# A four-layer graph kernel on eight cores: one small weight load issued earlier, and three key transfers each issued when its part is written

## The chip, the cores and the metric

The kernel runs on the eight cores of one Trainium2 chip. Every core works on four graphs of its own and reads the same weights; the cores exchange nothing. The metric is the device time of one execution in microseconds, which the slowest core sets.

## The reference

Each of 32 graphs has x (256 nodes, 128 features) and a sparse weighted adjacency matrix adj (256 x 256). Four layers run in turn, each on the layer-normed, rectified x and each added to x:

```python
h = relu(layernorm(x)); x = x + L0(h, adj)   # gate*(adj @ (h@theta)*norm*norm) + (1-gate)*(h@W_h), elu
#   gate = sigmoid(h @ W_t + b_t)
h = relu(layernorm(x)); x = x + L1(h, adj)   # softplus(xn@W_self + (I - A_norm)@xn @ W_neigh)
h = relu(layernorm(x)); x = x + L2(h, adj)   # (eps*h + adj@h) @ W1 + b1, rmsnorm, silu, @ W2 + b2
h = relu(layernorm(x)); x = x + L3(h, adj)   # 8 heads: softmax(leaky(q_i + k_j + mask)) @ features
#   q = feat_proj @ q_w + q_b;  k = feat_proj @ k_w + k_b;  then @ fp_w + fp_b, sigmoid
```

## The kernel before

The rows of a graph (256) are two halves of 128 partitions. The program is written out by hand for each engine: one list of calls such as `project(0, 0)` or `scores(1, 0, 0)`, where the first number is the graph p. An engine works through its list in order and stops at a wait on a semaphore until another engine or a transfer has raised it. There is no scheduler: the lists alone set the order.

Loads come through two queues. SyncE (SP) issues `x_in` and `A` (the adjacency) of graphs 0 to 3, then the small vectors, then the large weights of the later layers. ScalarE (ACT) issues the four 64 KB weight matrices of the first layers and `b_t`, the 128 numbers added in the gate: `load_theta`, `load_w_h`, `load_w_t`, `load_b_t` all raise the semaphore `i_proj`, and `load_w_self` raises another. `b_t` lands in row 0 of `bt_pad`, which GpSimd (POOL) has set to zero before; the wait on `p_const` in `load_b_t` stands for that.

How layer 0 begins for graph 0: VectorE (DVE) takes the moments of `x_in`; ACT computes the reciprocal deviation (`log_var`, `rstd`, lines 546 and 550); DVE writes `xn` (L1078); TensorE (PE) transposes `A` (`adj_transpose`, L1642) and `xn` (`transpose0`, L1579); ACT writes the rectified transpose `ht` (`relu_ht0`, L554). Then `project(0, 0)` and `project(0, 1)` multiply `ht` by the three matrices in `w_proj` and add `b_t` by a matmul of `ones` with `bt_pad` (L1575):

```python
if r == 0:
    pe.wait_ge(i_proj, LOADED * 4)
    pe.wait_ge(columns_ready[p], C_0)
```

After more transposes and `prep_short`, `hop0(0)` multiplies the adjacency by the projected rows `y`. I call the moment at which it starts the start of hop 0; in the trace it is the group of eight matmuls ps_s<-y,AT. Among the calls of this stretch are `keep_warm`, matmuls of `ident` into an unused bank.

In layer 3 the scores of graph p are one matmul of `qk_cols` (queries and keys as columns) with `key_rows`. Each key is held as a sum of three bf16 parts. ACT writes part 0 (`logits_high`, L639, semaphore `columns_ready[p]` at C_QK), DVE the remainder (`logits_rest`, L1256), part 1 (`logits_mid`, L1261) and part 2 (`logits_low`, L1265); these three raise `qk_split[p]` to 1, 2 and 3. `keys(p)` in SP's list copies the three parts into three rows of `key_rows` with one 4 KB transfer each, and `scores(p, 0, 0)` on PE waits for all of them. After `keys(3)` SP's list holds only the stores of the results. Between the scores and the attention, DVE takes row minima (`row_minimum`, L1280, writes `S`) and the leaky slope (`leaky`, L1293), ACT the exponentials (`exp`, L678).

Of the kernel before, what the change touches and what calls it, by code (L numbers as in the profile page):

```python
# [14 lines left out]
def four_layer_gnn_kernel(nc, x, adj, theta, w_h, w_t, b_t, gamma, beta, w_self, w_neigh, epsilon,  # L15
# [34 lines left out]
    C_ADJ, C_0, C_1, C_ZH, C_Z, C_3, C_QK = range(1, 8)  # L50
# [5 lines left out]
    with ctx:  # L56
        def sb(name, shape, dt=fp32):
            return ctx.enter_context(nc.sbuf_tensor(name, shape, dt))
# [4 lines left out]
        def sem(name):  # L63
            return ctx.enter_context(nc.semaphore(name))

        def graph_sem(name):
            return [sem(f"{name}{p}") for p in range(GRAPHS)]
# [12 lines left out]
        bt_pad = sb("bt_pad", [P, D])  # L80
# [117 lines left out]
        p_const = sem("p_const")  # L198
# [20 lines left out]
        columns_ready = graph_sem("columns_ready")  # L219
# [21 lines left out]
        qk_split = graph_sem("qk_split")  # L241
# [20 lines left out]
        @block.sync  # L262
        def _(sp):
            def load(dst, src, semaphore):
                sp.dma_start(dst, src).then_inc(semaphore, LOADED)  # L265

            def row(vector):
                return vector.rearrange("(a n) -> a n", a=1)

            def load_graph(p):  # L270
                load(x_in[p][:, :, :], x_v[p], x_loaded[p])
                load(A[p][:, :, :], adj_v[p], adj_in[p])

            load_graph(0)
            load_graph(1)
            load_graph(2)
            load_graph(3)
            for k, vector in enumerate((gamma, beta)):
                load(short_rows[k:k + 1, :], row(vector), i_short)
            for k, vector in enumerate((q_w, k_w)):  # L280
                load(short_rows[2 + k:3 + k, :], vector.rearrange("d a -> a d"), i_short)
            load(short_rows[4:4 + HB, :], b1.rearrange("(b p) -> b p", p=P), i_short)
            load(short_rows[4 + HB:4 + 2 * HB, :], rms_w.rearrange("(b p) -> b p", p=P), i_short)
            load(short_rows[4 + 2 * HB:4 + 2 * HB + HEADS, :], fc_b.rearrange("(h e) -> h e", e=P), i_short)
            load(w_l1[:, D:2 * D], w_neigh, i_l1)
            load(w1_sb[:, :], w1, i_w1)
            load(rmsw_rows[:, :], row(rms_w).to_broadcast([P, HID]), i_w1)
            load(fc_sb, fc_w, i_heads)
            load(fp_sb[:, :, 0:D], fp_w.rearrange("(h e) d -> e h d", e=P), i_heads)
            load(fpb_rows[:, :], row(fp_b).to_broadcast([P, D]), i_heads)  # L290
            load(w2_sb[:, :, :], w2.rearrange("(b p) d -> p b d", p=P), i_mlp)
            load(b2_rows[:, :], row(b2).to_broadcast([P, D]), i_mlp)
            load(eps_col[:, :], epsilon.to_broadcast([P, 1]), i_scalars)
            load(qkb_sb[:, 0:1], row(q_b), i_scalars)
            load(qkb_sb[:, 1:2], row(k_b), i_scalars)

            def mark_rows(i):

                sp.wait_ge(p_pick, 1)
                sp.wait_ge(p_rows, i + 1)  # L300
                for h in range(HEADS):
                    load(key_rows[i][h:h + 2 * GROUP + 1:GROUP, h, :], ones_bf[:, :], keys_ready[i])

            def keys(p):

                sp.wait_ge(p_rows, p % 2 + 1)
                sp.wait_ge(qk_split[p], 3)
                if p >= 2:

                    sp.wait_ge(scored, 2 * UNITS * (p - 1))  # L310
                for part in range(3):
                    load(key_rows[p % 2][ROWS + part:ROWS + part + 1, :, :],
                         qk_cols[p][GROUP * part + HEADS:GROUP * part + 2 * HEADS, :], keys_ready[p])

            def store(p):
                sp.wait_ge(result_ready, p + 1)
                load(out_v[p], x_in[p][:, :, :], stored)

            for i in range(2):
                mark_rows(i)  # L320
            for p in range(GRAPHS):
                keys(p)
            for p in range(GRAPHS):
                store(p)
            sp.wait_ge(stored, LOADED * GRAPHS)

        @block.gpsimd
        def _(pool):
            def prep_const():
                pool.memset(bt_pad[:, :], 0.0)  # L330
                pool.memset(ident[:, :], 0.0).then_inc(p_const, 1)
                pool.memset(ones[:, :], 1.0)
                pool.memset(ones_bf[:, :], 1.0).then_inc(p_pick, 1)
                pool.wait_ge(p_const, 1)
                pool.affine_select(out=ident[:, :], in_=ident[:, :], compare_op=ALU.not_equal, fill=1.0,  # L335
                                   base=0, pattern=[[-1, P]], channel_multiplier=1).then_inc(p_const, 1)

# [84 lines left out]
            def normalise(p, u, j):  # L422
# [6 lines left out]
                last.then_inc(weights_ready, 1)  # L429

            prep_const()
            prep_rows(0)
            prep_zero()
# [69 lines left out]
        def _(act):  # L503
            def load_theta():
                act.dma_start(w_proj[:, 0:D], theta).then_inc(i_proj, LOADED)

            def load_w_h():
                act.dma_start(w_proj[:, D:2 * D], w_h).then_inc(i_proj, LOADED)

            def load_w_t():  # L510
                act.dma_start(w_proj[:, 2 * D:3 * D], w_t).then_inc(i_proj, LOADED)

            def load_b_t():
                act.wait_ge(p_const, 1)
                act.dma_start(bt_pad[0:1, :], b_t.rearrange("(a n) -> a n", a=1)).then_inc(i_proj, LOADED)

            def load_w_self():
                act.dma_start(w_self_sb[:, :], w_self).then_inc(i_l1, LOADED)

            def table_log_exp():  # L520
                act.preload_act_table_set("natural_log_exp_and_others")  # L521
# [4 lines left out]
            def adj_evac(p):  # L526

                act.wait_ge(turned[p], T_ADJ)
                for m in range(HALVES):
                    last = act.activation(AT[p][:, m, :], layer_banks[p][0][:, m * N:(m + 1) * N], ACT.Copy,  # L530
                                          accum_out=sums[p][:, R + m:R + m + 1])
                last.then_inc(columns_ready[p], 1)
# [9 lines left out]
            def log_var(p, norm):  # L542

                moments, guard = ((2, ln_guard), (8, ln_guard_sq), (10, ln_guard), (12, ln_guard))[norm]
                act.wait_ge(moments_ready[p], moments)
                act.activation(lv[p][:, :], mv[p][:, :, 1], ACT.Ln, bias=guard[:, 0:1]).then_inc(rstd_ready[p], 1)

            def rstd(p, norm):
                act.wait_ge(rstd_ready[p], 2 * norm + 1)
                act.activation(rs[p][:, :], lv[p][:, :], ACT.Exp, scale=-0.5).then_inc(rstd_ready[p], 1)  # L550
# [143 lines left out]
                act.activation(ZH[p][:, :, :], ZH[p][:, :, :], ACT.Sigmoid).then_inc(sigmoid_ready, 1)  # L694

            load_theta()
            table_log_exp()
            load_w_h()
            load_w_t()
            load_w_self()  # L700
            log_var(0, 0)
            rstd(0, 0)
            load_b_t()
            adj_evac(0)
            relu_ht0(0)
            degree_logs(0)
# [866 lines left out]
        def _(pe):  # L1573
# [14 lines left out]
            def keep_warm(count):  # L1588

                for _ in range(count):  # L1590
                    mm(ps_o[:, 0:P], ident[:, :], ident[:, :])
# [221 lines left out]
                last.then_inc(attended, 1)  # L1813


            pe.wait_ge(p_const, 2)
            keep_warm(1)
            keep_warm(1)
            keep_warm(1)
# [250 lines left out]
```

## Time and profile before

| | us |
|---|---|
| Median of three runs (lowest, highest) | 141.55 (141.18, 142.17) |
| The profiled execution, its own time | 141.37 |
| Its span on the slowest core, core 3 | 139.5 |
| Spans of all cores, 0 to 7 | 136.8, 138.5, 137.4, 139.5, 135.3, 137.1, 137.7, 138.7 |
| Busy on core 3: PE, DVE, ACT, POOL | 127.4, 114.2, 112.8, 81.6 |

The span runs from the first to the last instruction of a core; 1.9 us of the profiled execution lie outside that of core 3. Busy time is the time in which an engine had an instruction under way. PE matmuls overlap and their ends are modelled, so a busy PE may still be one that works below its speed.

### The profile page before, as it was taken

Reading aid. Unit: us, or ns where it says so; the run is one execution under the profiler, and the core shown is the slowest. Engines: PE = TensorE matmul, PEld = TensorE weight load, DVE = VectorE, ACT = ScalarE, POOL = GpSimd, SP = SyncE. Lnnn points to the kernel's source line nnn. Section 1 sums busy time; section 2 is a strip of 40 time slices with the busy share of each in tenths; the row PEclk is TensorE's granted clock in tenths of the full one; section 3 lists DMA queues with packets and bytes.
Section 4 is the critical chain, followed back from the end, with each engine's and each line's share of the span. In section 5 each row is a group of like instructions: output and inputs, shape, how many; then the busy total and the mean of one; then the engine's idle time right before and its main releaser. Section 6 shows DMA issues by size and latency. Waiting matters only on the chain.

```text
span 139.5 us, 3056 instructions; the slowest of 8 cores (135.3 to 139.5 us)
## 1 busy us (share of the span) xinstructions
PE 127.4 (91%) x895; PEld 112.6 (81%) x895; DVE 114.2 (82%) x496; ACT 112.8 (81%) x342; POOL 81.6 (58%) x125
## 2 busy tenths in 40 slices
PE   4759999999899999699899799998999999999990
PEld 4747778888799979588688798896889998999980
DVE  0472499999998799889999988998889988849842
ACT  3153799977779997698998989999998998998931
POOL 8920455065558227970294479799998988982000
PEclk9999999999999999999999999999999999999999
DMA  3898760000000000000000000000000000000013
GB/s 76 236 261 107 264 171 5 2 6 0 0 5 0 2 0 0 6 5 2 0 2 0 8 0 0 0 0 8 0 0 4 5 5 0 0 0 5 0 48 102
DMA packets 6765, 4.66 MB, mean 33 GB/s; under 512 B 697, under 2 KB 6366, under 8 KB 6750
## 3 DMA queue, kind: packets, MB, share of 16 engines
q1 hardware_dynamic: 6172, 4.22, 11.7%
q10 hardware_dynamic: 578, 0.26, 0.8%
q8 instruction: 7, 0.11, 0.3%
q14 instruction: 8, 0.07, 0.2%
HBM read 3.88 MB, written 0.52 MB: 32 GB/s over the span
## 4 chain that ended last, share of the span: by engine, by line
PE 54%; DVE 22%; DMA 10%; ACT 5%; issue 4%; SPq 3%; DVEq 0%
PE ps_o L1810 19%; PE ps_s L1575 10%; PE ps_x L1575 10%; PE ps_t L1794 5%; DMA bt_pad<-L_gnn_b_t_dram 4%; DMA key_rows<-qk_cols 4%; PE ps_x L1794 3%; PE ps_t L1575 3%; SPq L265 3%; DVE st L1065 2%; DMA x_in<-x_dram 2%; DVE S L1280 2%; DVE S L1293 2%; PE ps_o L1575 1%; DVE xn L1078 1%
## 5 line engine op out<-in xcount | busy, mean ns | idle before, releaser
L428 POOL TENSOR_SCALAR S<-S,rc 128x256 f32<-128x256 f32 x56 | 35.1, 642 | 12.4 <-DVE rc L1299 12.3
L1810 PE MATMUL ps_o<-G,ET 128*128 128x128 f32 x256 | 33.6, 276 | 0.0
L678 ACT ACTIVATE S<-S,nm 128x256 f32<-128x256 f32 x64 | 32.0, 504 | 1.5 <-DVE S L1293 1.5
L1810 PEld LDWEIGHTS ps_o<-G,ET 128*128 128x128 f32 x256 | 31.7, 192 | 0.9 <-issue 0.3
L1280 DVE CUSTOM_DVE_ANT_0 S<-ps_s,A 128x256 f32<-128x256 f32 x64 | 24.1, 418 | 2.4 <-issue 2.2
L1293 DVE SCALAR_TENSOR_TENSOR S<-S 128x1024 f32<-128x1024 f32 x16 | 19.4, 1212 | 0.0
L1575 PE MATMUL ps_s<-key_rows,qk_cols 128*128 128x512 bf16 x32 | 12.1, 384 | 2.6 <-DMA key_rows<-qk_cols 2.6
L1575 PE MATMUL ps_o<-ident 128*128 128x128 f32 x62 | 11.8, 324 | 1.8 <-POOL ident L335 1.8
L689 ACT ACTIVATE ET<-ps_t 128x512 f32<-128x512 f32 x20 | 11.8, 592 | 2.0 <-PE ps_t L1794 1.3
L678 ACT ACTIVATION_READ_ACCUMULATOR S<-S,nm 128x1 f32 x64 | 12.4, 194 | 0.0
L1575 PEld LDWEIGHTS ps_o<-ident 128*128 128x128 f32 x62 | 10.7, 236 | 2.1 <-POOL ident L335 1.8
L1794 PE MATMUL ps_t<-ident,S 128*128 128x128 f32 x80 | 12.0, 273 | 0.0
L1794 PEld LDWEIGHTS ps_t<-ident,S 128*128 128x128 f32 x80 | 9.6, 141 | 0.5
L388 POOL TENSOR_SCALAR xn<-x_in,mv,rs 128x128 f32<-128x128 f32 x4 | 3.5, 882 | 9.9 <-ACT rs L550 9.9
L1575 PEld LDWEIGHTS ps_s<-key_rows,qk_cols 128*128 128x128 bf16 x32 | 3.0, 97 | 5.9 <-DMA key_rows<-qk_cols 3.2
L1794 PE MATMUL ps_x<-ident,S 128*128 128x128 f32 x48 | 7.2, 273 | 0.0
L644 ACT ACTIVATE G<-ps_x 128x512 f32<-128x512 f32 x12 | 7.0, 586 | 0.0
L1575 PE MATMUL ps_x<-y,AT 128*128 128x128 f32 x48 | 6.7, 282 | 0.1
L521 ACT ACT_TABLE_LOAD x4 | 5.1, 1283 | 1.3 <-PEq L2059 1.2
L1575 PEld LDWEIGHTS ps_x<-y,AT 128*128 128x128 f32 x48 | 5.8, 191 | 0.3 <-ACT y L665 0.2
L1794 PEld LDWEIGHTS ps_x<-ident,S 128*128 128x128 f32 x48 | 5.8, 141 | 0.3
L1575 PE MATMUL ps_x<-w_high,zt_high 128*128 128x512 f32 x12 | 6.0, 502 | 0.0
(253 smaller groups left out, 350.4 us busy)
## 6 DMA issues: line engine op xcount, KB each, us to landing
A<-adj_dram SPq DMA_DIRECT2D x4, 256.0 KB, 6.7
x_in<-x_dram SPq DMA_DIRECT2D x4, 128.0 KB, 6.2
w_sb<-L_gnn_W_dram SPq DMA_DIRECT2D x2, 256.0 KB, 6.0
G<-L_gnn_fc_w_dram SPq DMA_DIRECT2D x1, 512.0 KB, 8.5
G<-L_gnn_fp_w_dram SPq DMA_DIRECT2D x1, 512.0 KB, 9.1
out_dram<-x_in SPq DMA_DIRECT2D x4, 128.0 KB, 1.9
rmsw_rows<-L_gnn_rms_weight_dram SPq DMA_DIRECT2D x1, 256.0 KB, 8.1
key_rows<-ones_bf SPq DMA_DIRECT2D x16, 1.5 KB
```

Of the source, the lines that this page charges most:

```text
L265: sp.dma_start(dst, src).then_inc(semaphore, LOADED)
L388: last = pool.tensor_scalar(xn[p][:, r, :], src[:, r, :], mv[p][:, r, 0:1], rs[p][:, r:r + 1], ALU.subtract, ALU.mult)
L428: last = pool.tensor_scalar(weights, weights, rc[n % RING][:, k:k + 1], 1.0, ALU.mult, ALU.mult)
L521: act.preload_act_table_set("natural_log_exp_and_others")
L644: act.activation(G[p][:, k // 2, 4 * (k % 2):4 * (k % 2) + 4, :].rearrange("p h d -> p (h d)"), feature_banks[p][k % 2][:, :], ACT.Copy).t ...
L678: ins = act.activation(scores_, scores_, ACT.Exp, bias=nm[n % RING][:, k:k + 1], scale=-1.0, accum_out=sm[n % RING][:, k:k + 1])
L689: act.activation(ET[j][:, :, :].rearrange("p a n -> p (a n)"), turn_banks[p][j][:, :], ACT.Copy)\
L1280: last = dve.tensor_tensor_reduce(S[n % RING][:, j, i, :], ps_s[i][:, j * N:(j + 1) * N], A[p][:, i, :], 1.0, 3e38, ALU.add, ALU.min, mx[n ...
L1293: dve.scalar_tensor_tensor(out=flat, in0=flat, scalar=SLOPE, in1=flat, op0=ALU.mult, op1=ALU.min)\
L1575: return pe.matmul(dst, left, right, start=start, stop=stop)
L1794: last = pe.transpose(turn_banks[p][j][:, m * N + i * P:m * N + (i + 1) * P], S[n % RING][:, j, i, m * P:(m + 1) * P], ident[:, :])
L1810: last = pe.matmul(ps_o[:, i * D:(i + 1) * D], ET[j][:, m, i * P:(i + 1) * P], G[p][:, m, h, :], start=(h == 0 and i == 0 and m == 0), sto ...
```

## The change

Four edits. ACT's list issues `b_t` as its second transfer, in place of its fifth behind the first `rstd`, and the first load of the function table of ACT moves behind all five transfers. POOL's zeroing of `bt_pad` raises `p_const` itself, so that the early issue waits for that alone; the other waits on `p_const` count one more. `keys(p)` waits for part 0 alone, issues its transfer, and then waits for part 1 and part 2 one by one.

```diff
             def keys(p):
 
                 sp.wait_ge(p_rows, p % 2 + 1)
-                sp.wait_ge(qk_split[p], 3)
+                sp.wait_ge(columns_ready[p], C_QK)
                 if p >= 2:
 
                     sp.wait_ge(scored, 2 * UNITS * (p - 1))
                 for part in range(3):
+                    if part > 0:
+                        sp.wait_ge(qk_split[p], part + 1)
                     load(key_rows[p % 2][ROWS + part:ROWS + part + 1, :, :],
                          qk_cols[p][GROUP * part + HEADS:GROUP * part + 2 * HEADS, :], keys_ready[p])
...
             def prep_const():
-                pool.memset(bt_pad[:, :], 0.0)
+                pool.memset(bt_pad[:, :], 0.0).then_inc(p_const, 1)
                 pool.memset(ident[:, :], 0.0).then_inc(p_const, 1)
...
-                pool.wait_ge(p_const, 1)
+                pool.wait_ge(p_const, 2)
...
             load_theta()
-            table_log_exp()
+            load_b_t()
             load_w_h()
             load_w_t()
             load_w_self()
+            table_log_exp()
             log_var(0, 0)
             rstd(0, 0)
-            load_b_t()
...
-            pe.wait_ge(p_const, 2)
+            pe.wait_ge(p_const, 3)
```

ACT at the start of the program, before the change (a row is the line, the operation and its tiles; `lv` and `rs` are the first `log_var` and `rstd`):

```order
L505 DMA w_proj<-L_gnn_theta_dram 128x128
L521 ACT_TABLE_LOAD
L508 DMA w_proj<-L_gnn_W_h_dram 128x128
L511 DMA w_proj<-L_gnn_W_t_dram 128x128
L518 DMA w_self_sb<-L_gnn_W_self_dram 128x128
L546 ACTIVATE lv<-mv,ln_guard 128x2
L550 ACTIVATE rs<-lv 128x2
L515 DMA bt_pad<-L_gnn_b_t_dram 1x128
```

The same stretch of ACT in the changed kernel:

```order
L507 DMA w_proj<-L_gnn_theta_dram 128x128
L517 DMA bt_pad<-L_gnn_b_t_dram 1x128
L510 DMA w_proj<-L_gnn_W_h_dram 128x128
L513 DMA w_proj<-L_gnn_W_t_dram 128x128
L520 DMA w_self_sb<-L_gnn_W_self_dram 128x128
L523 ACT_TABLE_LOAD
L548 ACTIVATE lv<-mv,ln_guard 128x2
L552 ACTIVATE rs<-lv 128x2
```

The row of `bt_pad` moved ahead of three weight matrices, and the table load behind them.

SP at the key transfers of graphs 0 to 2, before, with what each waits for:

```order
L265 DMA key_rows0<-qk_cols0 1x8x256 [waits qk_split0,p_rows]
L265 DMA key_rows0<-qk_cols0 1x8x256 x2
L265 DMA key_rows1<-qk_cols1 1x8x256 [waits qk_split1,p_rows]
L265 DMA key_rows1<-qk_cols1 1x8x256 x2
L265 DMA key_rows0<-qk_cols2 1x8x256 [waits scored,qk_split2,p_rows]
L265 DMA key_rows0<-qk_cols2 1x8x256 x2
```

The same place in the changed kernel:

```order
L265 DMA key_rows0<-qk_cols0 1x8x256 [waits columns_ready0,p_rows]
L265 DMA key_rows0<-qk_cols0 1x8x256 [waits qk_split0] x2
L265 DMA key_rows1<-qk_cols1 1x8x256 [waits columns_ready1,p_rows]
L265 DMA key_rows1<-qk_cols1 1x8x256 [waits qk_split1] x2
L265 DMA key_rows0<-qk_cols2 1x8x256 [waits scored,columns_ready2,p_rows]
L265 DMA key_rows0<-qk_cols2 1x8x256 [waits qk_split2] x2
```

No transfer changed its place; the first of each three waits for an earlier event, and the other two have a wait of their own.

## Rows read from the trace of the kernel before

**Rows 1.** Chain of work that ended last, core 3: start us, us, what

```profile
4.79 5.43 DMA bt_pad<-L_gnn_b_t_dram
10.27 2.08 PE ps_s L1575 x4
...
15.80 1.17 PE ps_s L1575 x8
...
57.31 1.80 DMA key_rows<-qk_cols
```

**Rows 2.** Span and mean granted TensorE clock of two cores

```profile
core 3: 139.5 us, clock 1.000
core 4: 135.3 us, clock 0.996
```

**Rows 3.** PE timeline, core 3, start: start us, us, instructions, idle before

```profile
7.66 0.63 PE L1579 MATMUL ps_s<-ident,xn 128*128 128x128 f32 x2
...
10.27 1.65 PE L1575 MATMUL ps_s<-w_proj,ht 128*128 128x384 f32 x2 [1.54 <-DMA bt_pad<-L_gnn_b_t_dram]
```

**Rows 4.** PE timeline, core 4, start

```profile
8.21 0.90 PE L1575 MATMUL ps_s<-w_proj,ht 128*128 128x384 f32 x2 [0.44 <-DMA bt_pad<-L_gnn_b_t_dram]
...
11.55 1.16 PE L1575 MATMUL ps_s<-y,AT 128*128 128x128 f32 x8
```

**Rows 5.** PE timeline, core 2, start

```profile
8.64 1.34 PE L1575 MATMUL ps_s<-w_proj,ht 128*128 128x384 f32 x2 [1.88 <-DMA bt_pad<-L_gnn_b_t_dram]
```

**Rows 6.** Stretch of core 2: busy by engine; PEclk, DMA share, GB/s at the end

```profile
9.20:12.40 3.20, 3.20 (x11) 2.29 (x10) 2.17 (x9) 1.48 (x6) 0.00 (x0) 0.50 1.03 312
```

**Rows 7.** ACT timeline, core 3, start (ACTq: its transfers)

```profile
2.24 0.48 ACTq L518 DMA_DIRECT2D w_self_sb<-L_gnn_W_self_dram  x1
4.46 0.30 ACT L546 ACTIVATE lv<-mv,ln_guard 128x2 f32<-128x2 f32 x1 [1.96 <-DVE mv L1072]
...
8.63 0.39 ACT L554 ACTIVATE ht<-ps_s 128x256 f32<-128x256 f32 x1
```

**Rows 8.** DMA from 0 to 8.5 us, core 3: ACT's queue (q10)

```profile
q10 hardware_dynamic: 576, 0.26, 12.9%
```

**Rows 9.** DVE timeline, core 6, start

```profile
10.11 0.69 DVE L1084 TENSOR_REDUCE sums<-A 128x2 f32<-128x512 f32 x1 [0.73 <-DMA A<-adj_dram]
```

**Rows 10.** ACT timeline, core 3, from 54 to 64 us

```profile
54.10 0.45 ACT L639 ACTIVATE qk_cols<-ps_s,qk_bias 16x256 bf16<-16x256 f32 x1
...
58.39 1.28 ACT L624 ACT_TABLE_LOAD   x1
59.68 1.16 ACT L629 ACTIVATE G<-G 128x512 f32<-128x512 f32 x2
...
63.22 0.51 ACT L678 ACTIVATE S<-S,nm 128x256 f32<-128x256 f32 x1 [0.47 <-DVE S L1293]
```

**Rows 11.** DVE timeline, core 3

```profile
5.03 0.60 DVE L1078 TENSOR_SCALAR xn<-x_in,mv,rs 128x128 f32<-128x128 f32 x2 [0.60 <-ACT rs L550]
...
55.09 0.28 DVE L1261 CAST qk_cols<-qk_rest 16x256 bf16<-16x256 f32 x1
55.41 0.42 DVE L1265 TENSOR_TENSOR qk_cols<-qk_rest,qk_cols 16x256 bf16<-16x256 f32 x1
...
59.69 0.06 DVE L971 MEMSET fence<- 128x1 f32 x1 [0.93 <-PE ps_s L1575]
```

**Rows 12.** SP timeline, core 3: issues of the keys of graph 0

```profile
55.90 2.05 SPq L265 DMA_DIRECT2D key_rows<-qk_cols  x3
```

**Rows 13.** PE timeline, core 3: first scores of graphs 0, 1, 2

```profile
59.16 0.60 PE L1575 MATMUL ps_s<-key_rows,qk_cols 128*128 128x512 bf16 x2 [1.15 <-DMA key_rows<-qk_cols]
...
78.65 0.39 PE L1575 MATMUL ps_s<-key_rows,qk_cols 128*128 128x512 bf16 x1 [0.85 <-DMA key_rows<-qk_cols]
...
96.61 0.39 PE L1575 MATMUL ps_s<-key_rows,qk_cols 128*128 128x512 bf16 x1 [0.57 <-DMA key_rows<-qk_cols]
```

**Rows 14.** DMA issues, core 3: KB each, us from issue to landing

```profile
fpb_rows<-L_gnn_fp_b_dram SPq DMA_DIRECT2D x1, 64.0 KB, 9.9
```

## The prediction

> **What bounds the kernel now.** I read the chain of work that ended last first, because it names what each stretch waited for. On core 3 its first long piece is not work: it is the transfer of `b_t`, issued at 4.79 us and landed 5.43 us later, at 10.22 [rows 1]. The start of hop 0 follows at 15.80. Much later the chain goes through the last of the three key transfers, 1.80 us from 57.31 [rows 1]; this piece comes back in the same form for graphs 1 and 2.
>
> Next I read the PE timeline around these places. At 10.27 PE starts the first projection after 1.54 us without work, and the trace puts all of that down to `b_t` [rows 3]. At 59.16, 78.65 and 96.61, the first scores of graphs 0, 1 and 2, PE had idled 1.15, 0.85 and 0.57 us for the keys [rows 13], together 2.57 us. After 96.61 no row of PE up to its last matmul carries an idle time, so behind it what PE gains should reach the end. Graph 3's scores wait for no key.
>
> Third, all cores. Core 3 has a span of 139.5, core 4 one of 135.3 [rows 2]. Core 4 starts hop 0 at 11.55 [rows 4], core 3 at 15.80 [rows 1]. From there to the end the two need 123.75 and 123.7 us. So the whole difference of 4.2 us between them arises before hop 0, and the remainder of the program passes it on without loss. That is what makes the start worth its full size: a microsecond before hop 0 is one at the end.
>
> Why is core 4 so much faster there? Its projection starts at 8.21 and hop 0 follows after 3.34 us; core 3 needs 5.53 us between the same two points (10.27 to 15.80). The pair of 384-column matmuls takes 1.65 us on core 3 [rows 3] and 0.90 on core 4 [rows 4]: one PE works at 1.2 GHz, the other at 2.4. Core 2 shows a granted clock of 0.50 from 9.20 to 12.40 [rows 6], after PE had idled 1.88 us for `b_t` [rows 5]. So the wait costs twice, by its length and by the clock that is low after it. On core 3 the projection finds the low level.
>
> **The start: b_t.** Issued second, at about 1.2 us instead of 4.79, `b_t` with the 5.43 us of [rows 1] would land at about 6.7. What is late next? The projection also needs `ht`, finished at 8.63 + 0.39 = 9.02 [rows 7], and theta, W_h and W_t. The three matrices behind `b_t` are issued one transfer later, 0.48 us. All 576 packets of the four matrices were through by 8.5 us [rows 8], and the last needed one is W_t, whose place in the queue is now that of W_self; 8.5 is therefore a cautious bound, under 9.02. So PE starts at about 9.07 instead of 10.27: 1.2 us by position alone.
>
> Then the clock. If PE stays at the low level as now, hop 0 starts at 9.07 + 5.53 = 14.60: a gain of 1.2. If it works at the high level from there, as on core 4, at 9.07 + 3.34 = 12.41: a gain of 3.4. The idle time ahead of the projection would be 0.34 us (8.73 to 9.07), which is nearest to the 0.44 of core 4 [rows 4], and this speaks for the high level, if not from its first matmul. Against the full 3.4 stands that the slowest of eight cores counts, and that other loads come late on some: on core 6 DVE waited for the adjacency of graph 1 until 10.11 [rows 9], and PE transposes it before the second projection. Such a core, with hop 0 some 3.5 us behind that moment (the 3.34 of core 4 less the first projection, plus a stretch at the low level), would be at 13.5. I take the middle, 2.3, hop 0 of the slowest core at 13.5; ends 1.2 and 3.4.
>
> **The start: the table load.** It moves from beside the first issues to behind the fifth. The fourth ended at 2.24 + 0.48 = 2.72 [rows 7]; a fifth makes 3.2; the load takes 1.28 [rows 10]; so ACT is free at 4.5, and the first `lv` started at 4.46 [rows 7]. Loss 0.04 to 0.1 us. The work that hides it: `xn` was complete at 5.63 [rows 11] and PE took it up at 7.66 [rows 3], behind the transposes of the adjacency, a cover of 2.0 us. Without that cover the 0.1 would be paid in full. I cost it at nothing.
>
> The row of 58.39 ends at 59.67 and the next activation starts at 59.68 [rows 10]: nothing comes between a table load and its user. The Trainium skill (page "ScalarE: Activation LUTs", section "What ACT_TABLE_LOAD costs") adds a drain of about 1.38 us to every load of 1.28. The trace does not agree at this row. By the page `lv` would start near 5.9, 1.4 later, which is still under the cover; the sum would stay what it is on core 3, but a core whose adjacency lands early would lose up to that much.
>
> POOL's extra increment and the waits that count one more cost nothing: all three belong to events in the order of one engine, and `bt_pad` is its first memset.
>
> **The keys.** SP issued the three transfers of graph 0 in a row: 2.05 us from 55.90 [rows 12], the third at 57.31, landed at 59.11 [rows 1]. Part 0 is written at 54.10 + 0.45 = 54.55 [rows 10], part 1 at 55.09 + 0.28 = 55.37, part 2 at 55.41 + 0.42 = 55.83 [rows 11]. With its own waits SP issues part 0 at 54.6, part 1 at 55.4, and, an issue being 0.65 long, part 2 at 56.1, landing at 57.9: 1.2 us earlier. For graphs 1 and 2 part 2 is written long after part 1, so it gains the two issues ahead of it, 1.3 us. Each is more than PE's idle time there, so all 2.57 us of PE's waits go. Nothing is queued behind the new waits on SP but the next keys, which come some 18 us later, and the stores at the end.
>
> How much of it reaches the end? Behind the first scores, DVE takes the minima. It had idled 0.93 us for them [rows 11] and after that is busy nearly without pause until 80, so it can follow by 0.93 and not 1.15. ACT, further down, had idled 0.47 [rows 10] and must find the rest in later pauses. I take 0.8 of 1.15. At graph 1 PE gains 0.85 more, but DVE and ACT are almost full there; I take half, 0.4. At graph 2 PE has the longest list left, and I take all 0.57, 0.6. Sum 1.8. The lower end is 0.9, where only the pause of DVE is worth anything; the upper 2.6, all three waits.
>
> **The sum.** 141.37 - 2.3 - 1.8 = 137.3. The profiled execution lies 0.2 under the median of the runs, 141.55, so I forecast a median of 137.4. Ends: 1.2 + 0.9 = 2.1, so 139.4; 3.4 + 2.6 = 6.0, so 135.5.
>
> **Rivals.** *PE stays at 1.2 GHz.* The start gives only its 1.2, the keys 1.8: 138.5. For it: core 3 ran low up to hop 0 although PE was busy from 10.27 on; its first wait, for the adjacency, stays. Against: with 0.34 idle left it looks like core 4.
>
> *The keys are swallowed.* DVE and ACT, each over 110 us busy, take the gain back at once; only 0.9 or less remains: 141.5 - 2.3 - 0.9 = 138.3. For it: ACT's pause of 0.47. Against: PE has more work than either from 100 us on, and its waits are then gone.
>
> *The wait at the start only changes its name.* If W_t, or the adjacency of graph 1, or the small vectors for `prep_short`, end last and hold the slowest core near 15.5, the start gives 0.3 and the keys 1.8: 139.4. For it: [rows 9], and that 512 bytes took 5.43 us in that traffic. Against: W_t is bounded by 8.5.
>
> *Slower: the table load meets the traffic.* No row shows a table load while the DMA engines are full; the four of core 3 lie where they are idle. If it had to fetch through them, it would start at 3.2 and take as long as other transfers. With the longest of this phase, 9.9 us [rows 14], `lv` starts at 13.1, and since hop 0 is then 7.6 behind it (1.2 to `xn`, 0.5 transposes, 0.4 `ht`, 5.5 from the projection on), hop 0 starts at 20.7: 4.9 lost, 1.8 regained, 144.6. It turns slower once the load takes over 6.8 us. Against: every load shown takes 1.28.
>
> The same page of the Trainium skill says that the load copies a set which already lies in the engine. By that this rival has next to no chance; no run here shows where the set comes from.
>
> *It does not do what it says.* If part 0's transfer still waited for DVE, or `b_t` landed with the matrices behind it, I would see the times of before. The order of waits speaks against both; it is inside the last chance below.
>
> **How the numbers follow.** Forecast (136.0 to 138.0) 0.50; low clock 0.18; keys swallowed 0.15; wait renamed 0.08; both halves small, within 1%, 0.05; table load 0.02; anything else slower 0.02. Of the wait renamed, nearly all is still faster by over 1% (below 140.1). 1% is about what a measurement of this kernel can tell from no change. Faster 0.91, same 0.05, slower 0.04. The range, 135.5 to 139.9, takes in both ends of the sum and the third rival.
>
> **What would show it.** In the trace after: `bt_pad` releases nothing on PE; the first projection on core 3 starts within 0.1 us of `ht`; its 384-column pair takes 0.9 us rather than 1.65, or turns to that before hop 0; hop 0 of the slowest core starts near 13.5, and the span is that plus 123.7 less the gain of the keys, 121.9. The third key transfer is issued within 0.1 us of part 2 for graphs 1 and 2, and PE has no idle time ahead of its first scores. The first `lv` starts at 4.5. I am wrong if the time from hop 0 to the end remains 123.7, or if a wait on another load stands ahead of the projection.

## The result and the profile after

| | before | changed |
|---|---|---|
| Median of four runs on the same chip (lowest, highest) | 141.56 (141.18, 142.17) | 137.1 (136.57, 137.39) |
| The profiled execution, its own time | 141.37 | 136.57 |
| Its span on the slowest core | 139.5 (core 3) | 134.7 (core 7) |
| Start of hop 0 on that core | 15.80 | 13.01 |
| From there to the end | 123.7 | 121.7 |

The measured ratio is 0.9689 (95% interval 0.9646 to 0.9732): faster by 4.4 to 4.5 us, and 0.3 us under the forecast of 137.4. The profiled execution after the change is also the fastest of its four, 0.5 under their median, so between the two profiled executions the gain is 4.8. Executions in which the cores of one half of the chip run slow together are left out of the medians and ratios of this text.

The span of the slowest core splits as the prediction split it: 2.8 us before hop 0 (15.80 to 13.01), 2.0 behind it (123.7 to 121.7). The second number is the firm one. On all eight cores it was 123.6 to 123.8 before; after, it is 121.6 to 121.8.

The engines of the slowest core after, from the page (busy us, share, instructions):

```profile
span 134.7 us, 3056 instructions; the slowest of 8 cores (133.2 to 134.7 us)
PE 124.9 (93%) x895; PEld 110.6 (82%) x895; DVE 113.8 (84%) x496; ACT 112.5 (83%) x342; POOL 82.7 (61%) x125
```

The next view is the PE timeline of core 3 at the start, the core of [rows 3] (start us, us, instructions, idle before and its releaser):

```profile
7.74 0.44 PE L1581 MATMUL ps_s<-ident,xn 128*128 128x128 f32 x2 [0.83 <-DVE xn L1080]
8.02 0.39 PE L1577 MATMUL ps_o<-ident 128*128 128x128 f32 x2
8.75 0.91 PE L1577 MATMUL ps_s<-w_proj,ht 128*128 128x384 f32 x2 [0.35 <-DMA w_proj<-L_gnn_W_t_dram]
...
12.11 1.16 PE L1577 MATMUL ps_s<-y,AT 128*128 128x128 f32 x8
```

`bt_pad` releases nothing any more. The pair of 384-column matmuls takes 0.91 us where it took 1.65, and hop 0 follows 3.36 us after it instead of 5.53. These are the times of the high level, 2.4 GHz. The level is read from the durations here: the granted clock of core 3 is 1.000 before as well, although the same matmuls took almost twice as long. In this execution the pair takes 0.88 to 0.91 on all eight cores. But of the four executions behind the median two have one core each with a mean granted clock of 0.987, against 0.993 to 1.000 on all the others; that core is the slowest of its execution both times (137.39 and 137.26 us).

The same rows before the change, on core 3 and then on core 5, show something that the prediction did not use:

```profile
6.75 1.11 PE L1642 MATMUL ps_s<-ident,A 128*128 128x128 f32 x4 [0.70 <-DMA A<-adj_dram]
...
8.09 0.64 PE L1575 MATMUL ps_o<-ident 128*128 128x128 f32 x2
```

```profile
5.33 0.60 PE L1642 MATMUL ps_s<-ident,A 128*128 128x128 f32 x4
...
9.95 0.91 PE L1575 MATMUL ps_s<-w_proj,ht 128*128 128x384 f32 x2 [3.57 <-DMA bt_pad<-L_gnn_b_t_dram]
```

Core 3 was at the low speed already ahead of its wait for `b_t` (1.11 us for four transposes where core 5 has 0.60, and 0.64 for two matmuls of `ident` that take 0.39 after the change), so the wait did not bring its clock down. Core 7 was the same (1.11 us, and 0.63 for the two). On cores 1, 2 and 6 the granted clock did fall, to 0.50, behind the wait. And core 5, with the longest wait of all, 3.57 us, kept the high level, as did cores 0 and 4. So the length of a wait does not say by itself at which level the projection runs.

In the changed kernel the name behind core 3's wait is W_t, not `ht`. Core 5 has more of the same, and core 7, the slowest, has a wait of another kind just ahead of hop 0:

```profile
8.17 0.91 PE L1577 MATMUL ps_s<-w_proj,ht 128*128 128x384 f32 x2 [1.62 <-DMA w_proj<-L_gnn_W_t_dram]
```

```profile
8.45 0.88 PE L1577 MATMUL ps_s<-w_proj,ht 128*128 128x384 f32 x2 [0.86 <-ACT ht L556]
...
12.84 0.23 PE L1598 MATMUL ps_t<-ident,short_rows 20*128 20x20 f32 x1 [1.26 <-DMA short_rows<-L_gnn_fc_b_dram]
13.01 1.16 PE L1577 MATMUL ps_s<-y,AT 128*128 128x128 f32 x8
```

The chain of work that ended last on core 7 says the same (start us, us, what). Where [rows 1] had `bt_pad`, it now has the last of the small vectors, landed 4.13 us after its issue, and later a pair of GpSimd's operations (`xn`, 2.65 us from 57.00):

```profile
8.67 4.13 DMA short_rows<-L_gnn_fc_b_dram
```

ACT's timeline on core 7, answering to [rows 7] and its transfers:

```profile
1.21 0.58 ACTq L517 DMA_DIRECT2D bt_pad<-L_gnn_b_t_dram  x1
...
3.17 1.28 ACT L523 ACT_TABLE_LOAD   x1 [3.17 <-issue]
4.46 0.30 ACT L548 ACTIVATE lv<-mv,ln_guard 128x2 f32<-128x2 f32 x1
```

The keys, on core 2: SP's issues and the DVE and PE rows around graph 0, then those of graph 2's part 2 and its issue.

```profile
50.47 2.09 SPq L265 DMA_DIRECT2D key_rows<-qk_cols  x3
...
51.26 0.42 DVE L1267 TENSOR_TENSOR qk_cols<-qk_rest,qk_cols 16x256 bf16<-16x256 f32 x1
...
54.49 0.38 PE L1577 MATMUL ps_s<-key_rows,qk_cols 128*128 128x512 bf16 x1 [0.62 <-DMA key_rows<-qk_cols]
...
87.29 0.58 DVE L1267 TENSOR_TENSOR qk_cols<-qk_rest,qk_cols 16x256 bf16<-16x256 f32 x1
87.90 2.39 SPq L265 DMA_DIRECT2D key_rows<-qk_cols  x2
```

The first issue now starts before the second and third part exist. Part 2 of graph 2 is complete at 87.29 + 0.58 = 87.87 and its transfer is issued at 87.90. For graphs 1 and 2 no core waits for keys any more. For graph 0, seven of eight still do, 0.16 to 0.62 us.

### The profile page after: what moved, and what is told of

Same layout as the page of the kernel before. It is cut to its first block, busy times and chain, and to the rows that moved or that the text cites. A ratio compares the mean times of both kernels' runs of the same rounds, so it can differ in the third digit from the quotient of the medians.

```text
span 134.7 us, 3056 instructions; the slowest of 8 cores (133.2 to 134.7 us)
## 1 busy us (share of the span) xinstructions
PE 124.9 (93%) x895; PEld 110.6 (82%) x895; DVE 113.8 (84%) x496; ACT 112.5 (83%) x342; POOL 82.7 (61%) x125
## 4 chain that ended last, share of the span: by engine, by line
PE 61%; DVE 13%; POOL 6%; ACT 6%; SPq 5%; issue 4%; DMA 3%; POOLq 0%; DVEq 0%
PE ps_o L1812 21%; PE ps_x L1577 16%; PE ps_s L1577 8%; PE ps_t L1796 7%; SPq L265 5%; PE ps_x L1796 4%; POOL xn L390 3%; DMA short_rows<-L_gnn_fc_b_dram 3%; PE ps_t L1577 3%; DVE st L1067 2%; PE ps_o L1577 2%; PE ps_x L1581 1%; DVE mix L1121 1%; ACT L626 1%; ACT y L587 1%
## 5 line engine op out<-in xcount | busy, mean ns | idle before, releaser
L1577 PEld LDWEIGHTS ps_x<-w_sb,G 128*128 128x128 f32 x48 | 5.6, 192 | 1.2 <-issue 1.2
L1577 PE MATMUL ps_x<-w_sb,G 128*128 128x128 f32 x48 | 6.1, 280 | 0.3 <-ACT G L631 0.2
```

The source lines that it names most:

```text
L1577: return pe.matmul(dst, left, right, start=start, stop=stop)
```

## The experiments

All times are medians in us with the lowest and highest run. The kernel before took 141.94, 141.87 and 142.12 on the three chips used, so the ratios carry more than the plain numbers. "Rest" is the time from the start of hop 0 to the end of a core; it and the start of hop 0 come from the one profiled execution of each kernel. Spans are given to 0.1 us, so rests are no finer.

| | median (range) | ratio [95%] | slowest hop 0 | rest, most cores |
|---|---|---|---|---|
| keys only | 140.03 (138.95, 140.84) | 0.9868 [0.9775, 0.9961] | 15.45 | 121.6 to 121.8 |
| start only | 139.21 (138.51, 139.62) | 0.9826 [0.9759, 0.9893] | 12.85 | 123.65 to 123.8 |
| before, PE's wait filled | 139.54 (139.22, 139.79) | 0.9838 [0.9785, 0.9892] | 14.36 | 123.6 to 123.8 |
| table load early | 136.57 (135.76, 137.24) | 0.9628 [0.9556, 0.97] | 12.12 | 121.7 to 122.2 |
| short rows later | 136.95 (136.38, 137.67) | 0.9664 [0.9593, 0.9734] | 12.07 | 121.9 to 122.1 |
| changed, again | 136.99 (136.17, 138.1) | 0.966 [0.9587, 0.9733] | 13.67 | 121.7 to 121.9 |
| rows first | 137.65 (136.2, 137.96) | 0.9681 [0.9605, 0.9757] | 12.27 | 121.7 to 121.8 |
| rows first, fill | 136.62 (135.88, 137.9) | 0.9638 [0.9559, 0.9717] | 12.82 | 121.7 to 121.9 |
| the same, short loads earlier | 135.83 (135.59, 136.22) | 0.9567 [0.9499, 0.9636] | 12.63 | 121.6 to 121.9 |

**Keys only.** The kernel before with the edit of `keys(p)` alone.

```diff
-                sp.wait_ge(qk_split[p], 3)
+                sp.wait_ge(columns_ready[p], C_QK)
...
+                    if part > 0:
+                        sp.wait_ge(qk_split[p], part + 1)
```

> The kernel before with the key edit alone. If the two halves are independent, the time from hop 0 to the end is 121.8 us as in the changed kernel (123.7 before), hop 0 of the slowest core stays at 15 to 16 us, and the median is 2.0 below before, 139.6. Rival, the keys help only a program that starts earlier: the stretch from hop 0 to the end stays near 123.7 and the median near 141.5.

Measured 1.9 under before (140.03 against 141.94, three executions), close to the 2.0 expected. The rest is 121.6 to 121.8 on every core, all of the 2 us, and the start is that of before: the slowest core's PE timeline answers to [rows 3] and [rows 5].

```profile
9.42 1.65 PE L1577 MATMUL ps_s<-w_proj,ht 128*128 128x384 f32 x2 [2.14 <-DMA bt_pad<-L_gnn_b_t_dram]
...
15.45 0.82 PE L1577 MATMUL ps_s<-y,AT 128*128 128x128 f32 x5
```

**Start only.** The changed kernel with `keys(p)` as before.

> The changed kernel with the keys copied as before: only the early b_t and the table load behind the transfers. Independent halves: from hop 0 to the end 123.7 us, hop 0 of the slowest core at 12 to 13.5, median 2.5 to 2.8 below before, 139.0. Rival, the later stretch gives the early start back: more than 124.3 from hop 0 to the end and a median above 140.

Measured 2.7 under before (139.21 against 141.94); hop 0 at 11.58 to 12.85, the rest unchanged on six cores. The two halves don't need each other: their ratios take off 1.3% and 1.7%, and the whole change 3.1%. What was not expected: cores 0 and 5 have a rest of 124.1 and 124.7. On core 5 PE waited for a later weight, which it had not done when it came there later (PE's waits: operation, what released it, us in all, times, longest):

```profile
PE ps_t L1602 <- DMA rmsw_rows<-L_gnn_rms_weight_dram: 0.7, 1, 0.7
```

**Before, PE's wait filled.** The kernel before, with `b_t` as late as ever, and PE kept working while it waits.

```diff
             transpose0(0)
             keep_warm(1)
+            keep_warm(1)
+            keep_warm(1)
+            keep_warm(1)
+            keep_warm(1)
+            keep_warm(1)
             project(0, 0)
```

> The kernel before with five more keep_warm calls ahead of project(0, 0), so that PE has work while it waits for b_t, which lands as late as before. Theory, the wait costs by the clock too: the 384-column pair takes 0.9 us on all cores or nearly all, hop 0 follows the projection after 3.4 us instead of 5.0 to 5.7, hop 0 of the slowest core at 13 to 14, median 139.5 without b_t being a microsecond earlier. Rival, the clock level has another cause than the wait: hop 0 as late as before on the slowest core, median 141.5 (or later by the added work).

This separates the position of the projection from the speed behind it. The projection still starts late, at 8.43 to 9.93 on seven cores and at 10.80 on core 2. Yet the time from it to hop 0 is 3.35 to 3.56 on all eight cores, where five of the eight before had 5.0 to 5.7:

```profile
6.46 1.50 PE L1575 MATMUL ps_o<-ident 128*128 128x128 f32 x12
9.33 0.91 PE L1575 MATMUL ps_s<-w_proj,ht 128*128 128x384 f32 x2 [1.37 <-DMA bt_pad<-L_gnn_b_t_dram]
```

A wait of 1.37 us remains on this core, and the pair behind it still runs at the high level, with the twelve small matmuls ahead of the wait. Five useless calls took 2.4 us off the median (139.54 against 141.94), not far from the 2.7 of the early transfer. It is not one lucky profile: in the six executions of the kernel before on this chip 28 of 48 cores have a mean granted clock under 0.99, with PE filled none of 32, with the early transfer 3 of 32. So at the start most of the gain can be had from the clock alone, and the transfer's place is one way to it. What this shows is that more work of PE ahead of the projection brings or keeps the high level; it does not show how long a wait may be.

**Table load early.** The changed kernel with `table_log_exp()` back behind the first issue.

> The changed kernel with the first table load back in its old place, behind the first issue. Theory, the move is free: hop 0 and the time within 0.3 us of the changed kernel, 137.1, the first lv on cores whose moments come early 0.1 to 0.4 us sooner. Rival, the move behind five issues costs: cores start the projection up to 0.4 us sooner here and the median falls to 136.7.

136.57 against 137.1 and 136.99 for the changed kernel. That is where the rival had put the median (136.7), but the intervals overlap widely, and the projection starts no sooner (7.63 to 8.76, in the changed kernel 7.35 to 8.75). So no cost of moving the load can be told from noise; a few tenths are not excluded.

**Short rows later.** The changed kernel with PE's transposes of the small vectors behind `project(1, 0)`.

```diff
-            prep_short()
             hop0(0)
             project(1, 0)
+            prep_short()
```

> The changed kernel with the transpose of the short rows (prep_short) two places later in PE's list, behind hop0(0) and project(1, 0). In the trace of the changed kernel PE waited up to 1.3 us for the last of the short rows ahead of hop 0, on three cores of eight by 0.9 or more. Theory, this wait is what ends last on the slowest core now: hop 0 of the slowest core at 12.1 or less instead of 13.0, the slowest span 133.9, the median 0.5 to 0.9 below the changed kernel. Rival, the wait only moves behind hop 0 and is paid there: the stretch from hop 0 to the end grows from 121.8 by what hop 0 gains and the median stays.

The wait ahead of hop 0 is gone (slowest 12.07), but the median is that of the changed kernel run beside it, 136.95 and 136.99. The rest has grown by 0.2 on seven cores and to 123.35 on core 1, where PE met the next load:

```profile
22.25 0.66 PE L1611 MATMUL ps_t<-ident,G 128*128 128x128 f32 x4 [1.19 <-DMA fpb_rows<-L_gnn_fp_b_dram]
```

The outcome is the rival's, the median stays. On core 1 the rows show how: a core that is earlier runs into the weights behind. Where the 0.2 of the others goes was not followed.

**The changed kernel again**, beside the last one.

> The changed kernel once more, on the same chip as its variants: 137.1 us, from hop 0 to the end 121.8, hop 0 of the slowest core at 12 to 13.5 depending on when the short rows land.

Seven cores are much as in the first profile. Hop 0 is between 11.79 and 12.78 on them. Core 1 shows that the low clock is not gone for good (PE's timeline; then PE's busy time and at the end granted clock, DMA share and GB/s of 10 to 12 us):

```profile
7.67 0.44 PE L1581 MATMUL ps_s<-ident,xn 128*128 128x128 f32 x2 [1.47 <-DVE xn L1080]
...
8.67 1.55 PE L1577 MATMUL ps_s<-w_proj,ht 128*128 128x384 f32 x2 [0.34 <-ACT ht L556]
...
13.67 0.60 PE L1577 MATMUL ps_s<-y,AT 128*128 128x128 f32 x3
```

```profile
10.00:12.00 2.00, 2.00 (x9) 1.67 (x8) 1.35 (x7) 1.10 (x5) 0.00 (x0) 0.50 1.06 305
```

With 1.47 us lost to `xn` and 0.34 to `ht`, the clock fell as it did for `b_t` in [rows 6], and hop 0 of this core came 1.7 us later than with 3.35 behind the projection. Yet in the kernel with the early table load core 3 had waited 1.6 and 0.34 us for the same two, and its pair took 0.88.

**The keys of one graph at a time.** The changed kernel, with the split waits for graph 0, 1 or 2 alone (`split = p == 0`, and so on).

> The changed kernel with the transfers split in waits for graph 0 alone; graphs 1 to 3 wait for all three parts as before. Prediction's term: 0.8 us, so 122.9 from hop 0 to the end on a core whose PE is undisturbed (123.7 with none split, 121.8 with all). Rival, the DVE follows by its whole 0.9 and nothing takes it back: 122.8 or less. Second rival, GpSimd's normalised rows, for which DVE waited 0.6 us in the trace of the changed kernel, take most of it back: 123.4.

> The same for graph 1 alone. Prediction's term: 0.4 us, 123.3 from hop 0 to the end. Rival, all of PE's 0.85 arrives: 122.9.

> The changed kernel with the transfers split for graph 2 alone. Graph 0 alone left 123.08 us from hop 0 to the end, graph 1 alone 122.98, all of them 121.75, none 123.7. If the three gains add, graph 2 alone gives what is left, 0.58, and the stretch is 123.1. Rival, they depend on each other, graph 2's gain being there only when the others came first: 123.4 or more.

One run each: 137.97, 138.54, 138.3. The rest decides, as it differs by under 0.3 between most cores. It is 123.1, 123.0 and 123.0 in the middle, against 123.7: gains of about 0.6, 0.7 and 0.75 us, with a few cores longer through late weights. Their sum is 2.1, the three together gave 2.0. So the pieces add up almost fully, and the fear that each depends on the one before it falls. With one execution each the single pieces are rough: 0.75 for graph 2 is more than the 0.57 that PE had waited there.

**Rows first.** The table load early, and POOL's second big zeroing of `key_rows` ahead of the eight small ones, as this wait for `xn` was now on the path.

```diff
             prep_rows(0)
-            prep_zero()
             prep_rows(1)
+            prep_zero()
```

> The changed kernel with the table load early and GpSimd's second 1.8 us memset of key_rows ahead of its eight short memsets, not behind them. On cores whose x_in lands late, VectorE's second xn instruction ended only when that memset did, at 7.7 us, and PE waited 0.4 to 1.5 us for it. Theory, the memset holds up VectorE: the xn instructions take 0.6 to 0.9 us on every core, PE's wait for them ahead of the first projection is under 0.3 us, the first projection starts by 8.3 us on most cores and the median is 0.3 to 0.7 below the kernel with the early table load. Rival, VectorE waits for something else (its operands, the adjacency sum queued behind it): xn ends at 7.7 on such cores as before, and the time does not move.

The DVE and POOL timelines show what holds `xn`: first core 1 of the changed kernel's second run, then core 1 of this one.

```profile
5.33 2.28 DVE L1080 TENSOR_SCALAR xn<-x_in,mv,rs 128x128 f32<-128x128 f32 x2 [0.60 <-ACT rs L552]
5.73 1.81 POOL L352 MEMSET key_rows<- 128x2048 bf16 x1
```

```profile
3.49 1.79 POOL L352 MEMSET key_rows<- 128x2048 bf16 x1
...
4.75 1.70 DVE L1080 TENSOR_SCALAR xn<-x_in,mv,rs 128x128 f32<-128x128 f32 x2 [0.60 <-ACT rs L552]
5.23 1.06 POOL L343 MEMSET qk_cols<- 128x256 bf16 x4
```

In [rows 11] the pair took 0.60. In the two fences it ends just behind the zeroing that begins before its end: 7.61 and 7.54 in the first, 6.45 and 6.29 in the second. It can also be the other way round, as on core 6 of the changed kernel's second run, where the pair runs from 5.32, keeps its 0.60, and the zeroing from 5.73 takes 1.94 in place of 1.81. The Trainium skill (page "SBUF — State Buffer", section "Who interferes with whom") says that VectorE in its 2-port mode and GpSimd use one pair of ports, which one of them holds for a whole instruction; these rows agree, for an operation of GpSimd that only writes. The pair now ends near 6.4 on every core instead of up to 7.7, but it took 1.1 to 1.7 and not the 0.6 to 0.9 that I expected: it ends behind the last of the small zeroings. The median, 137.65, shows no gain; the kernel with the early table load alone had 136.57.

**Rows first, with fill.** Two more `keep_warm(1)` ahead of `project(0, 0)`.

> The same with two more keep_warm calls ahead of project(0, 0). Theory, after the change the slow executions are those in which one core's clock still falls after a wait of PE ahead of the projection (one core in the last profile, hop 0 at 13.7 against 12): no core falls, hop 0 of all cores within 11.3 to 12.8, median 0.2 to 0.4 below the one without. Rival, the added matmuls (0.2 us each at the high level) delay the projection on every core: median 0.2 above.

136.62, with a range as wide as ever, so the median decides nothing. The part on the clock held: no core of the four executions has a mean granted clock under 0.993. One core of the profile still had hop 0 4.98 us behind its projection, but at the high level (its pair took 0.91): it waited 1.13 us for the adjacency of graph 1 and 0.38 for the short rows. Four cores waited for W_t, up to 1.71 us.

**The same, short loads earlier.** The seven small vectors issued by SP ahead of the fourth graph, in place of behind it.

```diff
             load_graph(2)
-            load_graph(3)
...
             load(short_rows[4 + 2 * HB:4 + 2 * HB + HEADS, :], fc_b.rearrange("(h e) -> h e", e=P), i_short)
+            load_graph(3)
```

> The same with the seven short vectors issued by SP ahead of the loads of graph 3. Theory, the wait for the short rows ahead of hop 0 (up to 1.3 us) goes and graph 3's rows, 2.6 us later, are not needed before 16 us: no wait on short rows, hop 0 at 11.3 to 12.2, median 0.3 below the one without. Rival, graph 3's late rows and the loads behind them end last instead: PE or VectorE waits on them and the stretch from hop 0 to the end grows over 122.3.

135.83, with a range of 0.63 us, where the changed kernel's two sets of runs have 0.82 and 1.93. No core waits for the short rows, and no mean granted clock is under 0.993. The rival came in on two cores: the rest of cores 0 and 1 is 122.5 and 122.4, with PE waiting 0.66 us for `fpb_rows` on core 0 and 0.33 for `rmsw_rows` on core 1; both had started hop 0 early (11.30 and 11.41), and neither is the slowest. PE on core 7, to be set beside the fence of core 7 above:

```profile
8.20 0.88 PE L1577 MATMUL ps_s<-w_proj,ht 128*128 128x384 f32 x2 [0.22 <-ACT ht L556]
...
11.20 0.23 PE L1598 MATMUL ps_t<-ident,short_rows 20*128 20x20 f32 x1
11.53 1.16 PE L1577 MATMUL ps_s<-y,AT 128*128 128x128 f32 x8
```

The gain over the kernel run just before it is 0.8, more than the 0.3 expected. It is the fastest version seen. The interval of its ratio lies below that of the changed kernel's first comparison (0.9499 to 0.9636, 0.9646 to 0.9732) and overlaps that of the second. Which of its four edits beside the changed kernel carries it was not separated; the last is the one that took a wait off every core.

## Why the prediction was right, and where it was not

**What bounds the kernel: right, with exceptions.** A microsecond before hop 0 is one at the end on most cores. In the two single halves each half moved its own part of the span and left the other as it was. But a core that comes early can meet a later weight and lose some of it again: 0.4 and 1.0 us on two cores of the start alone, 1.6 on one core with the short rows later.

**The start, 2.3 predicted, 2.8 measured.** Position and clock both came in, and the clock on all eight cores of this execution. The filled wait shows that the clock was the larger share on the slow ones. The middle between 1.2 and 3.4 was too low for this execution; for the slowest core of the second one (hop 0 at 13.67) it was close.

**The clock as a price of the wait for `b_t`: half right.** It was read from core 3, where PE was slow before that wait began; and core 5, with 3.57 us, shows that a long wait need not be paid so. That 0.34 us of idle time would look like core 4's 0.44 pointed the right way, but core 4 is no example of a level kept: ahead of its wait its pair for `xn` took 0.63, as on core 3, and behind it the level was high. What the runs support is the result: with more work or less waiting ahead of the projection the low level is gone from nearly all cores.

**The slowest core at 13.5.** It was an estimate of the adjacency of graph 1 being late. Hop 0 was late there, but for another load: `short_rows`.

**W_t under 9.02: this step failed.** I took 8.5 as a bound because 576 packets of ACT's queue were through by then in [rows 8]. After the change, on the same core and in the same window, it was fewer, though only the 512 bytes of `b_t` came into this window in addition:

```profile
q10 hardware_dynamic: 557, 0.25, 10.9%
```

And `ht` came earlier than the 9.02 of [rows 7], since `xn` and the adjacency are ready at other times from core to core and run to run: it ended at 7.84, 8.59 and 7.16 on cores 1, 3 and 5. W_t ends last on these (waits of 1.10, 0.35, 1.62), against "within 0.1 us of `ht`". It cost little, since the projection still began at 8.75 or before. The error was to bound eight cores by the row of one.

**The wait renamed: partly true.** I gave it 8 in 100 and 139.4. The small vectors did become the last load ahead of hop 0, but with 0.9 to 1.3 us on three cores and hop 0 at 13.01, not 15.5.

**The table load: right.** `lv` starts at 4.46, 0.01 us behind the load, and the load takes 1.28 although the DMA engines are at work; on the other cores the load takes the same and `lv` starts at 4.47 to 5.0, on two of them because the moments come later. The slower rival is out. (Core 3 before has seven table loads, not four; all take 1.28.)

**The keys, 1.8 predicted, 2.0 measured.** The sum held, its parts less so: 0.8, 0.4 and 0.6 were worth about 0.6, 0.7 and 0.75 alone. Graph 1's gain was not halved by DVE and ACT. Graph 0's fell short, and "PE has no idle time ahead of its first scores" failed for it. SP issued the third transfer at 51.93 on core 2, 0.25 us behind part 2 as planned. But PE got the keys 2.3 us later, at 54.26, where [rows 1] had 1.80. The DMA view of core 2 shows where half of that lies. Fourteen packets of the transfer started between 53.15 and 53.35, and the last two only after 53.35; a packet of an instruction load, begun at 52.97, was still under way (4.8% of 16 engines over 0.7 us is 0.54 us of one engine):

```profile
DMA packets 14, 0.00 MB, mean 18 GB/s; under 512 B 7, under 2 KB 14, under 8 KB 14
```

```profile
DMA packets 2, 0.00 MB, mean 2 GB/s; under 512 B 1, under 2 KB 2, under 8 KB 2
```

```profile
q14 instruction: 1, 0.01, 4.8%
```

Before the change that packet had come and gone by 55.14, ahead of the third transfer's at 56.4. After the change, the three cores on which it ended soonest behind the third issue (1.3 us, against 1.5 to 1.6 on the others) have the shortest waits, 0 to 0.18. This is read from traces; no run took the packet away, so it is not shown to be the cause.

**DVE "busy nearly without pause until 80": failed on three cores.** On cores 1, 5 and 7 VectorE now pauses 0.5 to 0.6 us for GpSimd, whose normalization of the next graph takes 2.6 us for its two operations there, against 1.58 on the other cores and on core 3 before. On core 7:

```profile
59.67 0.29 DVE L1211 TENSOR_SCALAR h_rows<-xn 128x256 f32<-128x256 f32 x1 [0.62 <-POOL xn L390]
```

These are the three cores with the shortest waits for keys, and their rests (121.7, 121.6 and 121.7) are no longer than those of the others (121.7 to 121.8). So the new pause looked like a cost in the chain of core 7 and cost nothing that reached the end.

**The number.** Against the profiled execution the sum was 0.7 us too high: 2.3 and 1.8 forecast, 2.8 and 2.0 measured. The median is nearer to the forecast, 0.3 us, because the other three executions were slower than the profiled one. The two misses of the terms point the same way, so this nearness is partly luck.

## What to carry to other kernels

A transfer of a few hundred bytes on which TensorE waits belongs ahead of the bulk in its queue, and a part that is ready should be copied without waiting for its brothers. A wait of TensorE early in a program can be paid twice, by its length and by a low clock behind it, though not on every core and not in order of its length; here some filling work ahead of it bought most of that back without moving the load. Read the level from the duration of a known matmul as well as from the granted clock. When one wait goes, ask on every core, not on one, which load lands last now, and look at the weights behind it.

## What was not expected of the hardware

Before the change hop 0 came 3.35 us behind the projection on the three cores at the high clock level and 5.0 to 5.7 on the five at the low one for a part or all of the way. The waits ahead do not sort them: 3.57 us went with the high level, 0.42 and 0.51 together (core 7) with the low one. With the same late load and PE filled, no projection ran low throughout; the longest pair took 1.13. The granted clock read 1.00 on two cores whose matmuls took almost twice as long as on others. Zeroing by GpSimd went with a pair of VectorE that took 2.28 us in place of 0.60. A 4 KB transfer landed up to 0.5 us later where an instruction load lay on one of the sixteen engines at that time; that the one caused the other is not shown.
